# Expert weights requested at the end of the split, and the first tile's gated rows turned on TensorE

**Profiler page.** The page is one execution under the profiler, slowest core; times in us unless marked ns, Lnnn a source line. Parts: engine busy times, 40 slices in busy tenths (PEclk is TensorE's granted clock), DMA queues, the critical chain, the costliest instruction groups (busy, mean ns, idle before and its releaser), DMA issues.

```text
span 2987.3 us, 49030 instructions
## 1 busy us (share of the span) xinstructions
PE 2781.5 (93%) x17030; PEld 2266.5 (76%) x17031; DVE 1916.6 (64%) x2873; ACT 1022.1 (34%) x1948; POOL 983.1 (33%) x1148
## 2 busy tenths in 40 slices
PE   3799999999999986999999999999999999999999
PEld 3677777787777765877777777777778778888887
DVE  3787878888887745555455545545555647666676
ACT  4444444444445412333233323323333321111111
POOL 1344433444444424433333343333333311111111
PEclk7799999999999988999999999999999999999999
DMA  6555455454454443453454454454454336666665
GB/s 200 143 171 162 149 166 161 157 178 150 156 171 158 136 153 134 138 179 127 171 173 169 171 178 172 169 176 170 172 179 174 112 141 189 201 191 191 199 181 182
DMA packets 292526, 496.52 MB, mean 166 GB/s; under 512 B 102032, under 2 KB 171536, under 8 KB 289680
## 3 DMA queue, kind: packets, MB, share of 16 engines
q1 hardware_dynamic: 116976, 333.62, 33.0%
q10 hardware_dynamic: 140544, 88.10, 10.7%
q0 software_dynamic: 34880, 73.10, 7.9%
HBM read 378.10 MB, written 134.45 MB: 172 GB/s over the span
## 4 chain that ended last, share of the span: by engine, by line
PE 40%; DMA 10%; DVE 5%; ACT 4%; issue 2%; ACTq 1%; POOL 0%; SPq 0%; DVEq 0%; POOLq 0%
PE p_y_b L1592 14%; PE p_g_b L1606 13%; PE p_up_b L1606 13%; DMA mid_h<-h_b 6%; DMA h_b<-mid_h 3%; ACT w_hi L1363 3%; DVE w_lo L1441 2%; DVE h_t_b L1458 1%; DVE ht_lo_b L1463 1%; DVE th_b L1486 1%; ACT ht_hi_b L1387 1%; DVE h_b L1490 1%; ACT th_b L1425 1%; DMA xn<-mid_xn,idx_q 1%; DVE x_t_b L1474 0%
## 5 line engine op out<-in xcount | busy, mean ns | idle before, releaser
L1307 POOL DMA_INDIRECT xn<-mid_xn,idx_q x284 | 295.7, 1041 | 564.5 <-DVE x_t_b L1474 471.7
L1592 PE MATMUL p_y_b<-w_hi,ht_hi_b 128*128 128x512 f32 x840 | 341.3, 406 | 62.8 <-DVE ht_lo_b L1463 62.8
L1606 PE MATMUL p_g_b<-w_hi,xt_hi_b 128*128 128x512 f32 x840 | 329.6, 392 | 22.1 <-DVE xt_lo_b L1480 16.9
L1458 DVE STREAM_TRANSPOSE h_t_b<-h_b 128x512 f32<-128x512 f32 x104 | 115.5, 1110 | 360.0 <-DMA h_b<-mid_h 359.1
L1592 PE MATMUL p_y_b<-w_hi,ht_lo_b 128*128 128x512 f32 x840 | 336.2, 400 | 0.0
L1592 PE MATMUL p_y_b<-w_lo,ht_hi_b 128*128 128x512 f32 x840 | 335.5, 399 | 0.0
L1606 PE MATMUL p_g_b<-w_lo,xt_hi_b 128*128 128x512 f32 x840 | 329.0, 392 | 1.0
L1606 PE MATMUL p_up_b<-w_hi,xt_hi_b 128*128 128x512 f32 x840 | 327.4, 390 | 0.0
L1606 PE MATMUL p_up_b<-w_hi,xt_lo_b 128*128 128x512 f32 x840 | 327.4, 390 | 0.0
L1606 PE MATMUL p_g_b<-w_hi,xt_lo_b 128*128 128x512 f32 x840 | 327.4, 390 | 0.0
L1606 PE MATMUL p_up_b<-w_lo,xt_hi_b 128*128 128x512 f32 x840 | 327.2, 390 | 0.0
(11 more groups left out here) (223 smaller groups left out, 5593.2 us busy)
## 6 DMA issues: line engine op xcount, KB each, us to landing
mid_y<-y_b SPq DMA_DIRECT2D x73, 512.0 KB, 3.3
stage<-mid_g_row SPq DMA_DIRECT2D x64, 512.0 KB, 5.4
stage<-in_eg SPq DMA_DIRECT2D x16, 2048.0 KB, 8.5
stage<-in_eu SPq DMA_DIRECT2D x16, 2048.0 KB, 15.2
stage<-in_ed SPq DMA_DIRECT2D x16, 2048.0 KB, 9.9
mid_h<-h_b ACTq DMA_DIRECT2D x104, 256.0 KB, 2.5
h_b<-mid_h ACTq DMA_DIRECT2D x104, 256.0 KB, 2.7
mid_y<-in_x SPq DMA_DIRECT2D x34, 512.0 KB
```

The source lines that it names most:

```text
L1307: nc.gpsimd.indirect_dma_start(out=xg_parts[:, n, :], out_offset=None, in_=xn_flat, in_offset=bass.IndirectOffsetOnAxis(ap=idx_q[:, n:n + ...
L1458: nc.vector.transpose(h_t[:, :, :].rearrange("p k (j t) -> p t k j", t=4), h[:, :].rearrange("p (t i k) -> p t k i", t=4, k=FE // P)).then ...
L1592: last = nc.tensor.matmul(p_y[n][:, :], a[:, k, :], b[:, GUP + k, w], start=(k == 0 and m == 0), stop=(k == FE // P - 1 and m == 2))
L1606: mm = nc.tensor.matmul(out[:, :], a[:, k, :], w[:, k, o:o + FE], start=(k == 0 and m == 0), stop=(k == KD - 1 and m == 2))
```

**Starting point.**

| | before |
|---|---|
| median of 3 runs | 2996.3 us |
| the profiled execution's own time | 2988.89 us |
| its span | 2987.3 us |
| TensorE busy | 2781.5 us, 93% |
| VectorE, ScalarE, GpSimd busy | 64%, 34%, 33% |
| mean granted TensorE clock | 0.973 |
| from 1168 to 2400 us: TensorE busy, DMA share | 1171.37 of 1232 us, 0.48 |
| from 2400 to 2987 us: TensorE busy, DMA share | 575.61 of 587 us, 0.60 |
| gate, up, down weights of an expert, 2048 KB each: issue to landing | 8.5, 15.2, 9.9 us (medians) |
| `h` to memory, and back, 256 KB each: issue to landing | 2.5, 2.7 us (medians) |

**Computes.**

```python
probs = softmax(flat @ router_w.T); topk_w, topk_idx = top_k(probs, 2)     # 16 experts
shared = (silu(flat @ shared_gate_w) * (flat @ shared_up_w)) @ shared_down_w   # width 1024
xs = flat[sorted_tok]                       # tokens in the order of their experts
g = ragged_dot(xs, gate_w, group_sizes)     # 1024 -> 512 for each expert
u = ragged_dot(xs, up_w, group_sizes)
dn = ragged_dot(silu(g) * u, down_w, group_sizes)   # 512 -> 1024
out = shared + zeros.at[sorted_tok].add(sorted_w[:, None] * dn)
```

**Modification.** The loads of the next expert's gate and up weights are issued ahead of the `y` stores, as soon as the split has ended, and those of the down weights after the first store that follows. For the first tile of each expert, `h` isn't stored to memory: TensorE turns it into `p_h` after the fourth of eight blocks of the next tile's gate and up products, and ScalarE and VectorE make `ht_hi` and `ht_lo` from there. The two semaphores of the round trip are raised by hand, so that their counts stay as they were. All other tiles keep the way by memory.

```diff
--- before.py
+++ after.py
@@ -1173,13 +1173,14 @@
 
 
             body(0, None, 0, None, True, None, False)
-            body(1, 0, 0, None, False, "routed", False)
+            body(1, 0, 0, None, False, "first", False)
             with eng.Fori(2, start(eng, 1)) as i:
                 body(i, i - 1, 0, None, False, "routed", False)
             with eng.Fori(1, NE) as e:
                 begin = start(eng, e)
                 body(begin, lambda: start(eng, e, 1), e, None, True, "routed", False)
-                with eng.Fori(begin + 1, start(eng, e + 1)) as i:
+                body(begin + 1, begin, e, None, False, "first", False)
+                with eng.Fori(begin + 2, start(eng, e + 1)) as i:
                     body(i, i - 1, e, None, False, "routed", False)
             n = start(eng, NE)
             body(n, lambda: start(eng, NE, 1), NE, 0, True, "routed", False)
@@ -1189,10 +1190,9 @@
             body(n + (NCH - 1), n + (NCH - 2), NE, NCH - 1, False, "shared", True)
             finish(n + NCH, n + (NCH - 1), NE, NCH)
 
-        def start(eng, e, less=0, left=0):
-
-            return eng.value_load(starts_i[0:1, less, bass.ds(e, 1)], min_val=MIN_TILES - less,
-                                  max_val=MAX_TILES - left - less)
+        def start(eng, e, less=0):
+
+            return eng.value_load(starts_i[0:1, less, bass.ds(e, 1)], min_val=MIN_TILES - less, max_val=MAX_TILES - less)
 
         xn_quarters = t["xn"].rearrange("(c j t) (a d) -> c a j t d", t=4, j=32, a=4)
         xn_flat = t["xn"].rearrange("c (a d) -> (c a) d", a=4)
@@ -1237,16 +1237,15 @@
 
             def store_expert(e, after):
 
+                load_gate_up(after)
                 store_routed(start(sp, e, 1))
-                load_gate_up(after)
-                store_routed(start(sp, e, 0, MIN_TILES))
                 load_down(after)
-                with sp.Fori(start(sp, e) + 2, start(sp, e + 1)) as i:
+                with sp.Fori(start(sp, e) + 1, start(sp, e + 1)) as i:
                     store_routed(i - 1)
 
             load_gate_up(1)
+            load_down(1)
             store_routed(0)
-            load_down(1)
             with sp.Fori(2, start(sp, 1)) as i:
                 store_routed(i - 1)
             with sp.Fori(1, NE - 1) as e:
@@ -1386,9 +1385,9 @@
                 act.wait_ge(h_turned, i)
                 nc.scalar.activation(ht_hi[:, :, :], h_t[:, :, :], ACT.Copy).then_inc(ht_hi_rdy, 1)
 
-            def last_high(c):
-
-                act.wait_ge(ht_ps, 1)
+            def first_high(n):
+
+                act.wait_ge(ht_ps, n)
                 nc.scalar.activation(ht_hi[:, :, :], p_h[:, :, :], ACT.Copy).then_inc(ht_hi_rdy, 1)
 
             def x_high(i):
@@ -1417,7 +1416,9 @@
 
                 if not (isinstance(i, int) and i < 2) and (c is None or isinstance(c, int) and c < 2):
                     y_right(q)
-                if prev:
+                if prev == "first":
+                    first_high(e + 1)
+                elif prev:
                     if not first:
                         h_quarters(i)
                     turned_high(i, q)
@@ -1425,14 +1426,18 @@
                 nc.scalar.activation(th[:, :], p_g[:, :], ACT.Tanh, scale=0.5).then_inc(tanh_rdy, 1)
                 if not last:
                     x_high(i + 1)
-                    h_store(i)
-                if prev == "routed":
+                    if first and c is None:
+                        act.sem_inc(hs_out, 16)
+                        act.sem_inc(hq_in, 16)
+                    else:
+                        h_store(i)
+                if prev in ("routed", "first"):
                     y_left(q)
                 if first:
                     split_d(i, e, prev)
 
             x_high(0)
-            tiles(act, body, lambda i, q, e, c: last_high(c))
+            tiles(act, body, lambda i, q, e, c: first_high(NE + 1))
 
         @block.vector
         def _(dve):
@@ -1545,7 +1550,10 @@
             def body(i, q, e, c, first, prev, last):
                 if first:
                     split_gu(i, e)
-                if prev:
+                if prev == "first":
+                    dve.sem_inc(h_turned, 1)
+                    h_low(i, p_h)
+                elif prev:
                     turn_h(i)
                     h_low(i, h_t)
                 if not last:
@@ -1605,6 +1613,8 @@
                         for out, o in ((p_g, 0), (p_up, FE)):
                             mm = nc.tensor.matmul(out[:, :], a[:, k, :], w[:, k, o:o + FE],
                                                   start=(k == 0 and m == 0), stop=(k == KD - 1 and m == 2))
+                    if k == 3 and prev == "first":
+                        turn_h(i)
                 mm.then_inc(gu_ps, 1)
                 if prev:
                     down(i, e - 1 if first else e)
```

**Forecast.** TensorE was taken as the bound in the expert stage, so only its waits could be won: 85% of 56 us to go, minus 48, plus 10 for transposes, so 38 us less: 2958 us, range 2942 to 2982.

**Effect.** New time over old: 0.9726, so faster.

| | before | after |
|---|---|---|
| median of the timed runs | 2995.95 us (4 runs) | 2911.19 us (4 runs) |
| ratio after to before | | 0.9726, 95% interval 0.9705 to 0.9746 |
| span of the profiled execution | 2987.3 us | 2907.7 us |
| waits of TensorE for `ht_lo` in the expert stage | 62.8 us, 32 times | 5.4 us, 16 times |
| granted clock, 1168 to 2400 us | 0.98 | 1.00 |

The kernel is faster by 2.7%: 84.8 us between the medians and 79.6 us between the spans of the two traces. The traced execution of the kernel before (2988.89 us) is one of its quicker ones, which is where the two figures part.

A forecast was written before the change was run, and what follows sets the result against it.

The forecast's parts named there:

- What made the waits: Third tile of each expert: the second tile's h round trip through memory queues behind 6 MB of weights; longest wait 5.3 us.
- 16 long waits: Expert stage, down product waiting for ht_lo: about one long and one short wait per expert, 62.8 us in 32 waits.
- 56 us: Expert stage: the share of the 62.8 us of ht_lo waits put down to long ones, 16 times 3.5 us.
- both halves are needed: Expert stage: earlier requests free the second tile's h; the first tile's h, now falling in the load, does not use memory.
- minus 48: Expert stage: the gain expected from 85% of the 56 us of long ht_lo waits going.
- plus 10: TensorE, expert stage: price of four transposes for each of 16 experts, 0.63 us a time, 10 us in all.
- The way to the other side: Expert stage: x gathers delayed beside the weights cost each of 16 experts 3.5 us at the gate product; 3006 us; slower 0.07.

**Why the prediction found the mechanism and missed the size.**

**Main cause.** The change takes 15 long waits, one for each expert but the first, out of TensorE's stream in the expert stage: its waits for the turned `h` fall from 62.8 to 5.4 us, and with them goes a fall of TensorE's clock behind 14 of them, worth some 22.5 us. Together that is some 80 us, less 7.5 us for the new transposes; the spans differ by 79.6 us, and small terms given below make up the rest. The kernel takes 2911.19 us, 0.9726 of before (0.9705 to 0.9746), where 2958 us were forecast.

**What made the waits: right.** The prediction said that in an expert's third tile the round trip of `h` through memory queued behind the next expert's weights. In the trace of before, the store of `h` goes out about 8 us into the gate and up load and lands 8.3 to 9.2 us later in 14 of the 15 experts with a long wait (11.1 us in the other), against a median of 2.5 us; the read back then runs beside the down weights and takes 6.4 to 7.5 us in the 14, against 2.7 us. After the change the two take 2.3 to 4.3 and 2.6 to 3.9 us. The Trainium skill, "DMA: Bandwidth & Descriptors", section "Issuing engines are not separate DMA queues", says that transfers started by ScalarE, SyncE or GpSimd run on the same 16 DMA engines and interleave. The trace agrees: the store comes from ScalarE, the weights from SyncE, and the engines' share stood at 1.07 while the slowest store was under way. The prediction counted 16 long waits where there are 15; its 56 us for them is close to the 57.2 us that they took.

**That both halves are needed: right, without a price.** The prediction said that the first tile's `h` would now fall in the load and is kept off memory for that. With the earlier requests alone the kernel took 3048.14 us, 53 us more than before, with 116.1 us of waits; with the turn on TensorE alone it took 2997.53 us, no change (ratio 1.0007). Only together do they gain 85 us: the requests move the load from one tile's round trip to another's, and the turn removes the trip that it would hit. With the down weights alone put back to their late place the kernel took 2915.06 us, with an interval that overlaps that of the whole change. So the request that counts is the one for the gate and up weights. That request and the turn together gave the gain; the earlier request for the down weights shows none.

**Where it failed: the sum.** "I expect 85% of the 56 us to go, minus 48, plus 10, so 38 us less" priced a wait at its idle time only. The omitted term is the clock. Behind 14 of the 15 long waits (3.3 to 5.3 us of idling) six to twelve of the next matmuls came 0.43 us apart instead of 0.23, some 22.5 us in all by the trace. With the same waits filled by 14 matmuls each whose results nobody uses, 13 of the 14 falls were gone, the granted clock from 1168 to 2400 us was 1.00 in place of 0.98, and the kernel took 2971.85 us, 23.7 us less than before, though its down products started about as late (over the 15 waits 61.6 us behind the start of the product ahead of the wait, against 63.0). The granted clock was 0.56 to 0.59, as means of 4 us, behind the longest wait, and 1.00 ahead of it. The Trainium skill, "TensorE: Matmul & The Clock Gate", section "What's actually happening", puts an idle array at 1.2 GHz and a busy one at 2.4 GHz. The trace agrees behind 14 of the 15 waits; behind the other the matmuls kept the upper level. The page before gave a mean granted clock of 0.973, and the prediction made no term of it.

**Two smaller terms.** All of the long waits went, and with them 57.4 us of idle time, not 48. The transposes cost less than the 0.63 us that their row shows, since it is a busy time that overlaps its neighbours. TensorE after the change:

```profile
1692.27 0.39 PE L1614 MATMUL p_up_b<-w_lo,xt_hi_b 128*128 128x512 f32 x1
...
1692.50 0.63 PE L1587 MATMUL p_h_b<-ident,h_b 128*128 128x128 f32 x4
...
1692.88 0.48 PE L1614 MATMUL p_g_b<-w_hi,xt_hi_b 128*128 128x512 f32 x1
...
1693.20 0.40 PE L1614 MATMUL p_up_b<-w_hi,xt_hi_b 128*128 128x512 f32 x1
```

From the start of the matmul before them to that of the one behind is 0.61 us where 0.23 is usual, and the next step takes 0.32: 0.47 us for four transposes, 7.5 us for 16 sets. The sum with these terms is 57.4 + 22.5 - 7.5 = 72.4 us of the 79.6. Four small terms stand beside it in the two traces. The starts on either side of the 15 waits lie 59.6 us further apart than usual, 2.4 us more than the idle time of 57.2. The restarts behind them cost 0.12 us each, 1.8 us. The first 1169 us of the program ran 0.9 us sooner. And in the very last tile, which the change leaves alone, the clock fell in the trace of before and not in that of after, 1.6 us; that one is luck. Together they give 79.1 us.

**The way to the other side: not taken.** It was that gathers of x, running beside the weights from their start, come later. VectorE waited once for x for 6.1 us, but in the whole expert stage for 7.4 us in 4 waits, against 8.3 us in 2 before, and TensorE lost 0.8 us to it, once.

**What to carry to other kernels.**

Price a wait of the engine that bounds the kernel at its idle time and what its clock loses behind it; look at the spacing of the first matmuls after the wait. When a large load is moved ahead in time, look for the small round trip that it will meet there: moved alone, the load here made the kernel 53 us slower. Two changes of which neither helps alone, one without effect and one a loss, can be one good change, so test them together and apart.

**What was not expected of the hardware.**

- A 256 KB store that lands in 2.5 us (median) took 8.3 to 9.2 us, and once 11.1 us, with 4 MB of weights requested 8 to 10 us ahead of it, though the two came from different engines. In 12 experts it landed 0.2 to 0.4 us after the last of those weights.
- Behind 14 of the 15 long waits of the kernel before, matmuls ran at the lower clock; behind one of 3.41 us they did not, though shorter ones (3.27 and 3.33 us) had the fall behind them. The trace does not show why. TensorE at the start of that down product:

```profile
2160.13 0.49 PE L1592 MATMUL p_y_b<-w_hi,ht_hi_b 128*128 128x512 f32 x1 [3.41 <-DVE ht_lo_b L1463]
2160.46 0.39 PE L1592 MATMUL p_y_b<-w_hi,ht_lo_b 128*128 128x512 f32 x1
2160.69 0.39 PE L1592 MATMUL p_y_b<-w_lo,ht_hi_b 128*128 128x512 f32 x1
```

- In the last tile TensorE idles for only 1.9 us, behind four transposes, and in the kernel before the clock falls there as well, from the seventh step on; after the change, with the same 1.9 us, it does not. Of the six traces, before and after and the four experiments, four have this fall. The kernel before:

```profile
2975.98 0.50 PE L1592 MATMUL p_y_b<-w_hi,ht_hi_b 128*128 128x512 f32 x1 [1.90 <-DVE ht_lo_b L1463]
...
2977.86 0.63 PE L1592 MATMUL p_y_b<-w_hi,ht_lo_b 128*128 128x512 f32 x1
2978.28 0.63 PE L1592 MATMUL p_y_b<-w_lo,ht_hi_b 128*128 128x512 f32 x1
```

- Where 14 matmuls filled the wait, one expert still had a slow stretch of 7 steps: the one whose wait was longest, with 2.2 us left idle behind the fill. Behind the other fourteen waits there was none.
